# Loads and modulation table as ordered steps, x in 2 KB rows, and late fill matmuls in the scores' bank

### What is the reference?

```python
def block(x, c, wmod, attn, ffn):
    sa, ca, ga, sb, cb, gb = (silu(c) @ wmod).reshape(8, 6, 1, 128)  # its six parts
    ga, gb = sign(ga) * max(|ga|, 0.25), sign(gb) * max(|gb|, 0.25)
    x = x + ga * attn(layernorm(x) * (1 + ca) + sa)
    return x + gb * ffn(layernorm(x) * (1 + cb) + sb)
# block 0: 16 query heads, 4 key heads of 64 with rotary embedding, softmax over the 512 positions
# block 1: 16 heads of 8 with a gated relative bias; its attention runs over the 8 sequences
# ffn in both: gate and up 128 -> 352, down 352 -> 128; inputs and weights quantized to FP4 in blocks of 16
```

### What does the change do?

The fixed list of loads becomes steps of SyncE (`X`, `WM`, `WQ`, `CS`, `LW`, `LB`, `FZ`, `LA`, `XO`, `WO`); some stand ahead of the first shuffle and some between the shuffles. The table of modulation is written in four parts (`TB.0` to `TB.3`), and the wait for it stands at the gated output `W`; the low halves wait for none. The modulation weights and values lie in `table` until then, and the first rotary product no longer waits for `MD.1`. x and Wo are laid out on the host so that a partition's part of a sequence is one row of 2 KB, and that of Wo is one row too. ScalarE's code can issue shuffles, but its list has no such step. All five lists are in another order. From `JS.26` on the blank matmuls write `ps_s` and wait only for the last exponential; before, they waited for a bank of the ring. Some low halves and rotary sums change between VectorE and GpSimd. The `J` steps before hold 484 blank matmuls, 286 of them from `J.18` on; the `J` and `JS` steps after hold 612, 388 of them in the `JS` steps.

```diff
 ORDER = {
     "PE": (
-        "J.0.24 CT J.1.33 MT HT.0 J.2.46 MD.0 MD.1 K.0 HT.1 J.3.9 Q.0 V.0.0 J.4.8 V.1.0 J.5.37 B.0.0.0 J.6.3 "
-        "B.0.0.1 J.7.4 K.1 HT.2 HT.3 B.0.1.0 J.8.4 B.0.1.1 K.2 J.9.4 M.0.0 C.0.0.0 WT.0.0 J.10.4 C.0.0.1 Q.1 "
-        "J.11.5 C.0.1.0 B.1.0.0 D.0.0 B.1.0.1 C.0.1.1 B.1.1.0 D.0.1 B.1.1.1 K.3 M.1.0 C.1.0.0 D.0.2 WT.0.1 B.2.0.0 "
...
+        "J.0.29 CT J.1.3 MT J.2.20 HT.0 J.3.16 MD.0 MD.1 HT.1 J.4.3 K.0 J.5.16 Q.0 V.0.0 HT.2 J.6.5 V.1.0 J.7.5 "
+        "K.1 J.8.14 B.0.0.0 J.9.3 B.0.0.1 HT.3 B.0.1.0 B.0.1.1 J.10.13 M.0.0 K.2 C.0.0.0 B.1.0.0 C.0.0.1 B.1.0.1 "
+        "J.11.2 Q.1 WT.0.0 C.0.1.0 B.1.1.0 D.0.0 B.1.1.1 C.0.1.1 WT.0.1 PG M.1.0 K.3 C.1.0.0 D.0.1 B.2.0.0 D.0.2 "
...
+        "C.7.1.0 J.25.4 WT.1.1 FG.0.1 D.7.0 C.7.1.1 O.6.0 D.7.1 JS.26.7 FD.0.0 D.7.2 D.7.3 FY.0.0 JS.27.4 O.7.0 "
+        "JS.28.7 W.3 JS.29.5 FD.0.1 FT.0.2 JS.30.7 FG.0.2 FY.0.1 JS.31.33 FT.0.3 JS.32.4 FG.0.3 LT.0 JS.33.11 "
+        "FD.0.2 LP.0 JS.34.7 FY.0.2 JS.35.8 FD.0.3 LT.1 JS.36.5 FY.0.3 JS.37.5 LT.2 LP.1 LP.2 LT.3 JS.38.12 LP.3 "
+        "JS.39.48 PS.0 JS.40.5 OT.0 JS.41.15 PS.1 LY.0 JS.42.17 OT.1 JS.43.4 LY.1 PS.2 JS.44.9 OT.2 JS.45.4 LY.2 "
+        "PS.3 JS.46.45 FT.1.0 OT.3 JS.47.5 LY.3 FG.1.0 JS.48.6 FT.1.1 JS.49.19 FG.1.1 FT.1.2 JS.50.36 FD.1.0 "
+        "FG.1.2 JS.51.9 FT.1.3 JS.52.13 FD.1.1 FG.1.3 JS.53.6 FY.1.0 JS.54.8 FD.1.2 JS.55.10 FY.1.1 FY.1.2 JS.56.8 "
+        "FD.1.3 JS.57.6 FY.1.3"
...
     "ACT": (
-        "WS.0 XH.0 CT HT.0 PK XH.1 WS.1 MD.0 MD.1 HT.1 V.0.0 KH.0.0 XH.2 V.1.0 QH.0.0 WC.0 QH.0.1 XH.3 HT.2 KH.0.1 "
-        "HT.3 PM MX.0.0 M.0.0 C.0.0.0 WT.0.0 XH.4 C.0.0.1 KH.1.0 C.0.1.0 KH.1.1 C.0.1.1 MX.1.0 M.1.0 KH.2.0 QH.1.0 "
...
+        "CT XH.0 WS.0 HT.0 XH.1 MD.0 MD.1 WS.1 HT.1 XH.2 V.0.0 XH.3 HT.2 V.1.0 KH.0.0 WC.0 KH.0.1 QH.0.0 QH.0.1 PK "
+        "HT.3 MX.0.0 M.0.0 KH.1.0 C.0.0.0 C.0.0.1 KH.1.1 WT.0.0 C.0.1.0 PM KH.2.0 WT.0.1 MX.1.0 PG C.0.1.1 M.1.0 "
...
     "DVE": (
-        "LN.0 LN.1 WS.0 MT PK WS.1 HL.0 LN.2 LN.3 K.0 MD.0 KS.0.0 KS.0.1 Q.0 V.0.0 WQ.0 MD.1 V.1.0 B.0.0.0 B.0.0.1 "
-        "WR.0 PM K.1 B.0.1.0 LN.4 B.0.1.1 K.2 KS.2.0 LN.5 KS.2.1 Q.1 B.1.0.0 B.1.0.1 B.1.1.0 B.1.1.1 D.0.0 K.3 "
...
+        "LN.0 MT LN.1 PK WS.0 LN.2 MD.0 MD.1 WS.1 K.0 LN.3 Q.0 V.0.0 WQ.0 V.1.0 K.1 B.0.0.0 B.0.0.1 B.0.1.0 "
+        "B.0.1.1 WR.0 K.2 B.1.0.0 B.1.0.1 L.0.1 PM Q.1 L.0.3 B.1.1.0 B.1.1.1 LN.4 LN.5 K.3 B.2.0.0 B.2.0.1 D.0.0 "
...
     "POOL": (
-        "LN.0 LN.1 LN.2 LN.3 HL.1 QS.0.0 QS.0.1 HL.2 KS.1.1 KS.1.0 WM.0 LN.4 HL.3 L.0.1 L.0.0 L.0.2 L.0.3 QS.1.1 "
...
+        "LN.0 LN.1 HL.0 HL.1 LN.2 KS.0.0 KS.0.1 LN.3 QS.0.1 QS.0.0 HL.2 KS.1.1 KS.1.0 HL.3 WM.0 KS.2.1 KS.2.0 "
...
     "SP": (
-        "X.4 X.5 KD.0.0 KD.0.1 QD.0.0 QD.0.1 TB KD.1.0 KD.1.1 X.6 KD.2.0 X.7 KD.2.1 QD.1.0 QD.1.1 KD.3.0 FL KD.3.1 "
-        "KD.4.0 KD.4.1 QD.2.0 QD.2.1 KD.5.0 KD.5.1 KD.6.0 KD.6.1 QD.3.0 QD.3.1 KD.7.0 KD.7.1 PL FO.1.0 FO.1.1 "
-        "FO.1.2 FO.1.3"
+        "X.1 WM X.2 WQ CS X.3 LW LB FZ KD.0.0 KD.0.1 QD.0.0 QD.0.1 MO X.4 LA KD.1.0 X.5 KD.1.1 TB.0 XO KD.2.0 "
+        "KD.2.1 QD.1.0 QD.1.1 X.6 X.7 FL KD.3.0 KD.3.1 WO KD.4.0 KD.4.1 QD.2.0 QD.2.1 KD.5.0 KD.5.1 TB.1 KD.6.0 "
+        "TB.2 KD.6.1 QD.3.0 QD.3.1 KD.7.0 KD.7.1 PL TB.3 FO.1.0 FO.1.1 FO.1.2 FO.1.3"
     ),
 }
...
@@ -222,10 +224,10 @@
         raw = probs[:].rearrange("p a k c -> p (a k c)")
         wq_raw = raw[:, 0:1024]
         wkv_raw = raw[:, 2048:2560].rearrange("p (s n) -> p s n", s=2)
-        wmod = rcs[:].rearrange("p a s t l -> p (a s t l)")[:, 0:12 * D].rearrange("p (l n) -> p l n", l=2)
-        raw_lo = p_lo[0:B].rearrange("p a k c -> p (a k c)").bitcast(F32)
-        mod8 = raw_lo[:, 0:12 * D].rearrange("p (l c) -> p l c", l=2)
-        sgn, mag = (raw_lo[:, k:k + 2 * D].rearrange("p (u d) -> p u d", u=2) for k in (12 * D, 14 * D))
+        flat = table[:].rearrange("p n j d -> p (n j d)")
+        wmod = flat[:, 0:12 * D].rearrange("p (l n) -> p l n", l=2)
+        mod8 = flat[0:B, 12 * D:24 * D].rearrange("p (l c) -> p l c", l=2)
+        sgn, mag = (flat[0:B, k:k + 2 * D].rearrange("p (u d) -> p u d", u=2) for k in (24 * D, 26 * D))
 
 
         f_st, f_mv, f_rs = sb("f_st", [128, NT, 6]), sb("f_mv", [128, NT, 2]), sb("f_rs", [128, NT, 2])
...
+        table_in = [sem(f"table_in{n}") for n in range(NT)]
...
+        def shuffled(eng, kind, a):
+
+            u, m = a
+            turn = rope[kind[0], u] % 2
+            if kind == "KD":
+                from_below(eng, s_done, 4 * (u - NK) + 2 * m + 2)
+            else:
+                from_below(eng, s_done, 4 * (2 * u - 3) + 2 * m + 2)
+            for i in range(2):
+                wait_done(eng, kind[0] + "S", u, i)
+                for r in range(2):
+                    g, rows = 2 * m + r, slice(DH0 * r + 32 * i, DH0 * r + 32 * (i + 1))
+                    turned = rcs[32 * g:32 * (g + 1), turn, 0, i, :]
+                    if kind == "KD":
+                        eng.dma_start(k32[rows, u % NK, m, :], turned).then_inc(k_in[u % NK][m], 16)
+                    else:
+                        eng.dma_start(q32[rows, u % 2, :, 4 * m:4 * m + 4, :].rearrange("p b j e -> p b (j e)"),
+                                      turned.rearrange("p (b c) -> p b c", b=2)).then_inc(q_in[u % 2][m], 16)
+
         @block.sync
         def _(sp):
-            x_in = t["x"].rearrange("b (t p) d -> p b t d", p=128)
-            sp.dma_start(x_all[:, 0, :, :], x_in[:, 0, :, :]).then_inc(ld_xs[0], 16)
+            row = lambda name: t[name].rearrange("(o n) -> o n", o=1)
+            sp.dma_start(x_all[:, 0, :, :], t["x"][:, 0, :, :]).then_inc(ld_xs[0], 16)
             sp.dma_start(wmod[:, 0, 0:2 * D], t["wmod"][:, 0, 0:2 * D]).then_inc(ld_modT, 16)
             sp.dma_start(wkv_raw, t["wkv0"]).then_inc(ld_wkv, 16)
-            sp.dma_start(x_all[:, 1, :, :], x_in[:, 1, :, :]).then_inc(ld_xs[1], 16)
-            sp.dma_start(cossin[:], t["cossin"]).then_inc(ld_rope, 16)
-            sp.dma_start(wq_raw, t["wq0"]).then_inc(ld_wq, 16)
-            sp.dma_start(wmod[:, 0, 2 * D:6 * D], t["wmod"][:, 0, 2 * D:6 * D]).then_inc(ld_mod, 16)
-            sp.dma_start(wmod[:, 1, :], t["wmod"][:, 1, :]).then_inc(ld_mod, 16)
-            for b in range(2, XB):
-                sp.dma_start(x_all[:, b, :, :], x_in[:, b, :, :]).then_inc(ld_xs[b], 16)
-            for h in range(2):
-                sp.dma_start(x_own[OWN * h:OWN * (h + 1), :, :],
-                             t["x"][h::2, 0:OWN, :].rearrange("n p d -> p n d")).then_inc(ld_x, 16)
-            sp.dma_start(wo[:], t["wo0"].rearrange("(j p) n -> p j n", p=128)).then_inc(ld_x, 16)
+
...
-            load_ffn(0)
-            row = lambda name: t[name].rearrange("(o n) -> o n", o=1)
-            loads = [(w_q1[:, 0:D], t["wq1T"]), (w_q1n[:], t["wq1"]), (w_kv1[:, 0:D], t["wk1T"]),
-                     (w_kv1[:, D:2 * D], t["wv1T"]), (w_o1[:], t["wo1T"]), (mask[:], t["mask"]),
...
-            for dst, src in loads:
-                sp.dma_start(dst, src).then_inc(ld_l1, 16)
-            assert len(loads) == L1_LOADS
-
             for step in order["SP"]:
                 kind, a = step[0], step[1:]
                 if kind == "X":
 
                     b = a[0]
-                    sp.wait_ge(ln_x, b - XB + 1)
-                    sp.dma_start(x_all[:, b % XB, :, :], x_in[:, b, :, :]).then_inc(ld_xs[b], 16)
...
-                elif kind == "TB":
+                    from_below(sp, ln_x, b - XB + 1)
+                    sp.dma_start(x_all[:, b % XB, :, :], t["x"][:, b, :, :]).then_inc(ld_xs[b], 16)
+                elif kind == "CS":
+                    sp.dma_start(cossin[:], t["cossin"]).then_inc(ld_rope, 16)
+                elif kind == "WQ":
+                    sp.dma_start(wq_raw, t["wq0"]).then_inc(ld_wq, 16)
+                elif kind == "WM":
+                    sp.dma_start(wmod[:, 0, 2 * D:6 * D], t["wmod"][:, 0, 2 * D:6 * D]).then_inc(ld_mod, 16)
+                    sp.dma_start(wmod[:, 1, :], t["wmod"][:, 1, :]).then_inc(ld_mod, 16)
+                elif kind == "XO":
+                    for h in range(2):
+                        sp.dma_start(x_own[OWN * h:OWN * (h + 1), :, :], t["x"][0:OWN, h::2, 0, :]).then_inc(ld_x, 16)
+                elif kind == "WO":
+                    sp.dma_start(wo[:], t["wo0"]).then_inc(ld_x, 16)
+                elif kind == "FZ":
+                    load_ffn(0)
+                elif kind == "LW":
+                    for dst, name in ((w_q1[:, 0:D], "wq1T"), (w_q1n[:], "wq1"), (w_kv1[:, 0:D], "wk1T"),
+                                      (w_kv1[:, D:2 * D], "wv1T"), (w_o1[:], "wo1T")):
+                        sp.dma_start(dst, t[name]).then_inc(ld_l1, 16)
+                elif kind == "LB":
+                    sp.dma_start(mask[:], t["mask"]).then_inc(ld_l1, 16)
+                    sp.dma_start(bq[:], t["bq1"].rearrange("(p o) -> p o", o=1)).then_inc(ld_l1, 16)
...
+                elif kind == "LA":
```

(88 more changed lines are left out.)

### What did one profiled run look like?

How to read it: one execution, slowest core, us unless ns; L and a number is a source line. 1 busy time by engine, 2 the same in 40 slices (tenths; PEclk the granted TensorE clock), 3 DMA queues, 4 the chain that set the end, 5 groups by cost and what they waited for, 6 DMA issues and landing times.

```text
span 271.9 us, 6267 instructions; the slowest of 8 cores (269.8 to 271.9 us)
## 1 busy us (share of the span) xinstructions
PE 231.5 (85%) x2288; PEld 168.5 (62%) x2288; DVE 206.1 (76%) x460; ACT 133.5 (49%) x238; POOL 133.4 (49%) x158
## 2 busy tenths in 40 slices
PE   8996674898999899887999999587989968989674
PEld 5755452375676577465767776475665756967353
DVE  2359978679799998989997988667763665788882
ACT  2552356394768676664368566833253333131330
POOL 3305302949944988829788542132223883501211
PEclk9999799599999999999999999979999979999999
DMA  5983643993350123202231000000000000000001
GB/s 136 304 200 83 185 95 81 227 233 96 85 139 1 32 51 87 70 2 67 64 74 33 2 2 0 2 0 4 0 0 2 1 1 4 0 0 2 1 10 29
DMA packets 17016, 16.38 MB, mean 60 GB/s; under 512 B 2886, under 2 KB 13650, under 8 KB 16986
## 3 DMA queue, kind: packets, MB, share of 16 engines
q1 hardware_dynamic: 16826, 15.91, 23.6%
q10 hardware_dynamic: 160, 0.07, 0.1%
HBM read 9.37 MB, written 0.31 MB: 36 GB/s over the span
## 4 chain that ended last, share of the span: by engine, by line
PE 28%; DVE 18%; SPq 17%; DMA 9%; issue 8%; DVEq 7%; ACT 6%; POOL 4%; ACTq 0%; POOLq 0%
DMA table<-modulation 6%; SPq L440 4%; PE ps_s L572 4%; PE ps_m L615 3%; SPq L410 3%; SPq L429 2%; PE ps_m L607 2%; DVEq L995 2%; DVE nmx L980 2%; PE ps_m L684 2%; POOL probs L1210 2%; PE ps_s L566 2%; DVE f_s L883 2%; DMA q<-rcs 2%; PE ps_m L626 1%
## 5 line engine op out<-in xcount | busy, mean ns | idle before, releaser
L615 PE MATMUL ps_m<-blank 128*128 128x256 f16 x484 | 65.9, 286 | 19.4 <-DVE rcs L966 4.9
L615 PEld LDWEIGHTS ps_m<-blank 128*128 128x128 f16 x484 | 47.0, 102 | 34.5 <-DVE rcs L966 5.8
L356 POOL TENSOR_TENSOR p_lo<-probs 128x512 f16<-128x512 f32 x49 | 51.7, 1074 | 29.9 <-ACT probs L791 26.4
L980 DVE TENSOR_REDUCE nmx<-ps_m 128x2 f32<-128x1024 f32 x32 | 38.0, 1220 | 7.4 <-PE ps_m L543 7.2
L791 ACT ACTIVATE probs<-ps_s 128x1024 f32<-128x1024 f32 x32 | 32.7, 1021 | 15.7 <-PE ps_s L572 15.6
L572 PE MATMUL ps_s<-q,k 64*128 64x256 f32 x256 | 32.9, 376 | 0.0
L966 DVE TENSOR_TENSOR rcs<-ps_m,cossin 128x1024 f32<-128x1024 f32 x24 | 28.2, 1216 | 4.3 <-PE ps_m L474 2.5
L591 PE MATMUL ps_o<-v_hi,probs 128*128 128x65 f16 x256 | 27.4, 198 | 2.8 <-DVE p_lo L356 2.7
L591 PEld LDWEIGHTS ps_o<-v_hi,probs 128*128 128x128 bf16 x256 | 23.8, 100 | 8.6 <-issue 7.6
L592 PE MATMUL ps_o<-v_lo,probs 128*128 128x64 f16 x256 | 27.2, 196 | 0.0
L593 PE MATMUL ps_o<-v_hi,p_lo 128*128 128x65 f16 x256 | 27.2, 197 | 0.0
(11 more groups left out here) (218 smaller groups left out, 499.1 us busy)
## 6 DMA issues: line engine op xcount, KB each, us to landing
k<-rcs SPq DMA_DIRECT2D x64, 64.0 KB, 2.4
table<-modulation SPq DMA_DIRECT2D x2, 1280.0 KB, 13.1
x_all<-in_x SPq DMA_DIRECT2D x8, 256.0 KB, 5.3
q<-rcs SPq DMA_DIRECT2D x32, 64.0 KB, 2.0
cossin<-in_cossin SPq DMA_DIRECT2D x1, 512.0 KB, 9.3
probs<-in_wq SPq DMA_DIRECT2D x1, 512.0 KB, 10.1
wo<-in_wo SPq DMA_DIRECT2D x1, 512.0 KB, 8.7
rcs<-in_wmod SPq DMA_DIRECT2D x1, 384.0 KB, 9.2
```

Source lines behind the costliest of these rows:

```text
L356: return engine.tensor_tensor(lo, p, p.bitcast(BF16)[:, 1:2 * L:2], ALU.subtract)
L615: nc.tensor.matmul(ps_m[:, passed % 2, 1, 0:256], blank[:, 0:128], blank[:], start=True, stop=True)
L980: nc.vector.tensor_reduce(nmx[:, b % 2, jj, :, m], banks(j), axis=X, op=ALU.max, negate=True).then_inc(emptied(j), 1)
```

### How long did it take before?

| | |
|---|---|
| time, median of 3 runs | 274.36 us (273.61 to 275.45) |
| profiled execution | 273.86 us |
| its span, slowest core | 271.9 us |
| spans of all cores | 269.8 to 271.9 us |
| TensorE (PE) busy | 231.5 us, 85% |
| of that, matmuls on the blank tile | 65.9 us, 484 in the trace |
| VectorE (DVE) busy | 206.1 us, 76% |
| ScalarE (ACT), GpSimd (POOL) busy | 133.5 us, 133.4 us |
| HBM read, written | 9.37 MB, 0.31 MB |

### What was predicted before the run?

Once attention runs, VectorE was taken as the limit, busy 23.81 of 25 us with unchanged work. Taking 8 us of filled idle time from 274.4 us was said to give 266.5 us, range 258.5 to 273.

### Did it help?

The edit cost 1.1% of the run time.

| | before | after |
|---|---|---|
| time, median of 4 runs | 274.9 us | 278.1 us |
| ratio | | 1.0112 (1.0071 to 1.0154) |
| profiled execution | 273.86 us | 277.72 us |
| its span, slowest core | 271.9 us | 275.9 us |
| spans of all cores | 269.8 to 271.9 us | 270.8 to 275.9 us |

The kernel became 1.1% slower. The start did become shorter. The first lines are VectorE's timeline of the kernel after, slowest core (start, length, engine, line, operation), and the second ScalarE's; L982 is the rotary product, L808 the exponential.

A forecast was written before the change was run, and what follows sets the result against it.

The forecast's parts named there:

- The first rotary product: At the start: about 5 us sooner, near 16 us instead of 21.04, as the wait for the modulation weights in its buffer goes.
- The first shuffle: At the start, rotated keys: near 21 us instead of 28.43, as only loads that the first shuffles need go ahead.
- The first exponential: At the start of attention: near 43 us instead of 56, with not all 13 us reaching the end.
- The step that failed: Whole kernel: VectorE's work unchanged, so the end moves only by its filled idle time, about 8 us.
- 8 of 15.9 us idle: About half of VectorE's early idle time seemed recoverable, since x must still arrive and be normalized first.
- The 15.9: VectorE idle time: 7.95 us in the first stretch, 4.67 in the second, 3.27 from 40 to 55 us.
- The way to slower that was named: Early fills delay the last chain 6 us, split table collides with key shuffles: near 278 us; slower by over 1% 0.08.
- counting 0 for these fills: Layer-1 part after 180 us: about a hundred more fills should sit in TensorE's idle time, counted as 0.

### Why was the prediction wrong?

**The main cause.** The change brings the first exponential forward by 10.0 us (median of the cores). By the 17th of the 32 exponentials 3.9 us of that are left, and from the 17th to the 25th the new order loses 4.9 us, 37.9 us instead of 33.0, in waits that it makes itself: two small edits give all of it back. The largest wait is one VectorE sum of 128 by 128 elements, x_own + yg of the second gated output, which takes 4.52 us instead of 0.29 because it meets four GpSimd instructions in a row. With its second operand left in PSUM instead of SBUF it took 0.29 us on every core, and the time fell from 1.011 to 0.998 of the kernel before. With 2 instead of 24 blank matmuls ahead of a row maximum as well it fell to 0.994, and the 17th to the 25th exponential took 33.0 us again. With the same move for the sums of the layer-1 attention's output it came to 0.991 (0.986 to 0.995). So these three together are worth 1.0112 - 0.9906, 2.1% or 5.7 us, against a loss of 1.1%: with them the change is a gain of 0.9%.

**The start.** The first rotary product was forecast near 16 us, as it would no longer wait for the modulation weights that lay in its buffer. It came at 20.27 instead of 21.04. That wait was not what held it: before, the matmuls of the modulation ended at 19.60 us, and the product began at 21.04, 0.04 us behind the end of its own matmuls. After, its own matmuls end at 17.58 us, but the modulation of the table's gates and the weights' low halves still stand ahead of it on VectorE, until 20.3 us. The first shuffle was forecast near 21 us, with fewer loads ahead of it, and came at 24.00 instead of 28.43. Before, the first rotary sum, which it moves, ended at 26.66 us, so the loads held it by 1.8 us at most; after, the sum ends at 23.97, on GpSimd. The first exponential was forecast near 43 us and came at 45.39 instead of 56.13. The gain there was right in kind and 2 us short. About 4 of the 10 us are VectorE work that was put behind the first exponential: VectorE is busy 33.3 us ahead of it instead of 37.2 (medians).

**The step that failed** was that the end moves by the VectorE idle time that is filled, with VectorE's own work unchanged, so that 8 of 15.9 us idle would be saved. (The 15.9 leave out 20 to 40 us, and 274.4 - 8 is 266.4 and not the 266.5 that was written; neither matters.) Up to the first exponential VectorE's idle time did fall, from 18.9 to 12.5 us on the slowest cores, 6.4 us. But up to the last exponential its idle time only fell from 33.7 to 32.0 us, and its busy time rose from 141.1 to 145.0. The rise in busy time, 3.9 us, is not work: the sum that waits is by itself 4.2 us longer than the others of its kind. Most of the idle time came back behind that sum: TensorE waited 3.25 us for the row maximum behind it and fell to 1.2 GHz, for 6.8 us on the slowest core, for about 3.5 on six others and not at all on one, and 24 blank matmuls then kept VectorE waiting 3.39 us. The forecast took the length of an instruction for a constant, though the kernel before has such waits too (the sum of the second gated output took 0.70 us there), and did not ask which VectorE and GpSimd steps the new order would bring together. The 8 us were too many besides: with the three edits the idle time up to the last exponential is 29.3 us instead of 32.9 (medians), 3.5 us less.

**The clock.** One core kept the full clock after its 4.52 us sum. From the 21st to the 25th exponential it took 20.9 us, the slowest core, for 6.8 us of it at half clock, 23.3. So the clock costs up to 2.4 us. This stretch grew by 10.3 us (11.7 to 22.0, medians). With the sum's operand in PSUM and the 2 blank matmuls 17.1 us remain, so the sum, the fill and the clock behind them are 4.9 us of the 10.3. The rest is mostly work that the new order puts behind the 21st exponential: the stretch ahead of it, from the 17th, is 5.5 us shorter than before.

**The way to slower that was named** was another one: blank matmuls that run ahead in the tail, and the split table in the way of the shuffles. With the parts of the table sent out early the kernel stayed at 1.011. In the tail, cores without a waiting sum took 96.1 to 97.6 us from the last exponential to the end, and 95.7 to 97.2 before: counting 0 for these fills was about right. The two slowest cores took 98.9, and had a sum of 1.8 us there that elsewhere took 0.29. That sum is about half of their 2.8 us over the fastest tails. The rest came just ahead of it: on these two cores and on the two that took 97.6 the clock stood at 0.50 for about 3.4 us, some 45 us behind the last exponential, and on the four that took 96.1 it did not; before, it did on all eight. The fill that did cost time lay inside the attention and still waited for a bank.

**The page that bears on it.** The Trainium skill, page "SBUF — State Buffer", section "Who interferes with whom", says that a VectorE instruction with two SBUF inputs contends with a GpSimd instruction that reads SBUF, as its second input comes through a read interface that they share. By that rule, the trace agrees: 4.52 us with both in SBUF, 0.29 us with one in PSUM, under the same four instructions. The Trainium skill, same page, section "SBUF: two separate sides", says that the one that starts first has the pair for the whole instruction and the other blocks. Here the sum waited for four instructions and not only for the one that was running, and the measurement decides.

**What stays open.** In the run that had only the 24 blank matmuls cut to 2, the sum waited on one core for one of the four instructions only (1.30 us); why it got in there and not elsewhere the traces don't tell. That core took 16.8 us from the 21st to the 25th exponential, the others 18.5 to 19.9. No run changed the start alone, without the rest of the order, so how the 10 us there divide between the loads and the order is not shown. Nor is it shown why one core kept the full clock after a wait of the same kind (3.11 us).

### What carries over to other kernels?

Before steps are moved in time or between VectorE and GpSimd, list the VectorE instructions with two operands in SBUF and see what GpSimd runs beside them: a short one on the critical path can wait for a whole run of GpSimd instructions. Leave one of the operands in PSUM where it is there already; here that costs a bank held 0.4 us longer. Then look at the next such instruction: about half of the wait moved there. Count a lead at a milestone only after asking which work the new order has put behind it, and let no block of fill matmuls stand ahead of a matmul that another engine waits for.

### What did the runs show of the hardware that was not expected?

- A VectorE sum with two SBUF operands, 0.29 us alone, took 4.52 us and ended 0.15 us after four GpSimd instructions that ran without a gap (132.94 to 137.41 us); when one operand of the sum was moved to PSUM, a low half of the probabilities behind it took 2.73 us instead of 0.68 beside the same four.
- It is decided by tenths of a microsecond: in the tail a sum of the same form took 1.76 us when it came 0.35 us after a GpSimd instruction's start, and 0.29 us when it came 0.13 us ahead of one.
- After 3.25 us without work TensorE's granted clock stood at 0.50 on the slowest core until about 145 us, though it had matmuls again from 138.76 us; on another core, after 3.11 us without work, it stayed at 1.00.
